# Routing stage: low parts of the experts' weights on GpSimd beside the list, four raw buffers, group counts ahead of the second bias rows

## The edit

- The subtraction for the low parts leaves VectorE and goes to GpSimd. There two of them stand ahead of the select of the last tile, nine behind it, and five more behind a wait for the last batch's products.
- `rawm` has four buffers instead of two, and a load waits for the low part four blocks back. To make room, `upper2` takes the memory of the first tiles of `both`; the select that writes it waits for VectorE's first result.
- The second layer's blocks are loaded in the order 5, 6, 7, 0, ..., 4, so that the five that share memory with the batch buffers come last.
- On TensorE the two count products stand between the first layer's bias rows and the second layer's.
- On ScalarE a rounding and a bias copy alternate, twelve times, and four roundings follow.

The diff, cut to its core:

```diff
         e2_lo = W.sb("e2_lo", [P, EXPERTS, HC, D], F32R)
+        SHARED = 5
...
-        rawm = F2.two("rawm", [P, C * HID])
+        RAWS = 4
+        rawm = [F2.sb(f"rawm{s}", [P, C * HID]) for s in range(RAWS)]
...
-        upper2 = F2.sb("upper2", [P, P])
+        upper2 = both[:, 0:P // (2 * EXPERTS), :].rearrange("p t n -> p (t n)")
...
-        loads = [(e1_hi, e1_lo, E1, n) for n in range(EXPERTS)] + [(e2_hi, e2_lo, E2, n) for n in range(EXPERTS)]
+        loads = [(e1_hi, e1_lo, E1, n) for n in range(EXPERTS)] \
+            + [(e2_hi, e2_lo, E2, (n + SHARED) % EXPERTS) for n in range(EXPERTS)]
...
                 for i, (_, _, w, n) in enumerate(loads):
-                    if i >= 2:
-                        e.wait_ge(s_lo6, i - 1)
...
+                    if i >= RAWS:
+                        e.wait_ge(s_lo6, i - RAWS + 1)
...
+                e.wait_ge(s_rt, 1)
+                e.affine_select(out=upper2, in_=ones[:, :], compare_op=ALU.is_gt, fill=0.0, base=0,
                                 pattern=[[1, P]], channel_multiplier=-1).then_inc(s_c6, 1)
...
+                def low_weights(those):
+                    for i in those:
+                        hi, lo, w, n = loads[i]
+                        e.wait_ge(s_hi6, i + 1)
+                        e.tensor_tensor(lo[:, n, :, :].rearrange("p c n -> p (c n)"), rawm[i % RAWS][:, :],
+                                        hi[:, n, :, :].rearrange("p c n -> p (c n)").bitcast(F32), ALU.subtract)\
+                            .then_inc(s_lo6, 1)
+
+                low_weights(range(2))
                 e.wait_ge(s_rt, CHOSEN)
...
+                low_weights(range(2, len(loads) - SHARED))
+                e.wait_ge(s_perm, BATCHES)
+                low_weights(range(len(loads) - SHARED, len(loads)))
...
+                bias_rows(range(EXPERTS // 2))
                 e.wait_ge(s_rt, COUNTED)
                 of_groups = totals[:, :, :].rearrange("p k g -> p (k g)")
-                e.matmul(PCT[:, 0:2 * GROUPS], upper2[:, :], of_groups, start=True, stop=True)
+                e.matmul(PCT[:, 0:2 * GROUPS], upper2, of_groups, start=True, stop=True)
                 e.matmul(PCT[:, 64:64 + 2 * GROUPS], ones[:, :], of_groups, start=True, stop=True).then_inc(s_cnt, 1)
+                bias_rows(range(EXPERTS // 2, EXPERTS // 2 + EXPERTS))
...
                 for i, (hi, _, w, n) in enumerate(loads):
...
+                    e.activation(hi[:, n, :, :].rearrange("p c n -> p (c n)"), rawm[i % RAWS][:, :], ACT.Copy)\
                         .then_inc(s_hi6, 1)
+                    if i < EXPERTS // 2 + EXPERTS:
+                        bias_rows(i)
...
-                for i, (hi, lo, w, n) in enumerate(loads):
-                    e.wait_ge(s_hi6, i + 1)
-                    e.tensor_tensor(lo[:, n, :, :].rearrange("p c n -> p (c n)"), rawm[i % 2][:, :],
-                                    hi[:, n, :, :].rearrange("p c n -> p (c n)").bitcast(F32), ALU.subtract)\
-                        .then_inc(s_lo6, 1)
```

More of the change, by code:

```diff
@@ L2021, in gps_layer_kernel @@
         PL = F2.ps("PL", [P, 2, HT, 2])
-        s_in6 = [sem(f"s_in6{s}") for s in range(2)]
+        s_in6 = [sem(f"s_in6{s}") for s in range(RAWS)]
         s_small6 = sem("s_small6")
@@ L2044, in _ @@
                 for i, (_, _, w, n) in enumerate(loads):
[L2045 to L2048 removed]
+                    if i >= RAWS:
+                        e.wait_ge(s_lo6, i - RAWS + 1)
+                    e.dma_start(rawm[i % RAWS][:, :].rearrange("p (c n) -> p c n", n=w.shape[2]),
+                                w[n].rearrange("(c p) n -> p c n", p=P)).then_inc(s_in6[i % RAWS], 16)
             @block.gpsimd
@@ L2066, in _ @@
                        allow_small_or_imprecise_dtypes=True).then_inc(s_c6, 1)
-                e.affine_select(out=upper2[:, :], in_=ones[:, :], compare_op=ALU.is_gt, fill=0.0, base=0,
+                e.wait_ge(s_rt, 1)
+                e.affine_select(out=upper2, in_=ones[:, :], compare_op=ALU.is_gt, fill=0.0, base=0,
                                 pattern=[[1, P]], channel_multiplier=-1).then_inc(s_c6, 1)
@@ L2083, in _, with bias_rows @@
                 e.wait_ge(s_c6, 13)
[L2084 to L2093, removed]
+                def bias_rows(those):
+                    for i in those:
+                        if i >= 4:
+                            e.wait_ge(s_rows6c, i - 3)
+                        if i < EXPERTS // 2:
+                            e.matmul(PBB[i % 4][:, 0:HID], row_of[:, 2 * i, :], e1b_sb[:, :], start=True, stop=True)
+                            e.matmul(PBB[i % 4][:, HID:2 * HID], row_of[:, 2 * i + 1, :], e1b_sb[:, :], start=True,
+                                     stop=True).then_inc(s_rows6, 1)
+                        else:
+                            e.matmul(PBB[i % 4][:, :], row_of[:, i - EXPERTS // 2, :], e2b_sb[:, :], start=True,
+                                     stop=True).then_inc(s_rows6, 1)
+                bias_rows(range(EXPERTS // 2))
                 e.wait_ge(s_rt, COUNTED)
                 of_groups = totals[:, :, :].rearrange("p k g -> p (k g)")
-                e.matmul(PCT[:, 0:2 * GROUPS], upper2[:, :], of_groups, start=True, stop=True)
+                e.matmul(PCT[:, 0:2 * GROUPS], upper2, of_groups, start=True, stop=True)
                 e.matmul(PCT[:, 64:64 + 2 * GROUPS], ones[:, :], of_groups, start=True, stop=True).then_inc(s_cnt, 1)
+                bias_rows(range(EXPERTS // 2, EXPERTS // 2 + EXPERTS))
                 for b in range(BATCHES):
@@ L2112, in _, with bias_rows @@
                 e.activation(prob[:, :, :], prob[:, :, :], ACT.Exp).then_inc(s_exp, 1)
-                for i in range(EXPERTS // 2 + EXPERTS):
+                def bias_rows(i):
                     e.wait_ge(s_rows6, i + 1)
```

4 lines of the change are left out of this document (2 added, 2 removed).

## What the kernel has to compute

```python
logits = xf @ Wr + br                        # 6250 x 8
probs = softmax(logits); vals, idx = top_k(probs, 2)
for each expert e:                           # W1e 512x256, W2e 256x512
    h = relu(xf @ W1e + b1e);  y = h @ W2e + b2e
    out += cw[:, e] * y                      # cw: vals where e was chosen
```

## Baseline

| what | before |
|---|---|
| median of 3 executions | 3397.6 us |
| the profiled execution, its own time | 3401.0 us |
| its span (first to last instruction) | 3399.3 us |
| routing stage in the span | 2797 to 2914 us |
| granted TensorE clock, mean over the span | 0.92 |

### One profiled run, no edit

One profiled execution on the slowest core, in us unless ns is written; L12 is line 12 of the kernel. 1 busy time (PEld: TensorE's weight loads), 2 busy tenths in 40 slices (PEclk: granted clock), 3 DMA queues, 4 the chain that ended last, 5 costly groups with the idle time before them and its releaser, 6 DMA issues. The chain is left out here.

```text
span 3399.3 us, 49751 instructions
## 1 busy us (share of the span) xinstructions
PE 2864.6 (84%) x11444; PEld 1833.4 (54%) x11445; DVE 2230.7 (66%) x3576; ACT 609.6 (18%) x1075; POOL 2261.5 (67%) x2868
## 2 busy tenths in 40 slices
PE   5869999899788749978888888888886785599898
PEld 2438888645477637753333333333332673488687
DVE  9945555566566437767777777767765666566566
ACT  1013333201111113410000000000000341333232
POOL 0077777688888847757777777777775870365565
PEclk7979999999899969989999999999999557799999
DMA  2414444456567363437777777777777761676464
GB/s 100 132 54 152 152 154 153 168 174 213 192 211 247 119 226 127 136 126 215 214 218 219 214 221 217 214 218 213 216 216 157 244 216 38 201 259 239 157 197 143
DMA packets 283764, 618.95 MB, mean 182 GB/s; under 512 B 57670, under 2 KB 62799, under 8 KB 283624
## 3 DMA queue, kind: packets, MB, share of 16 engines
q0 software_dynamic: 120416, 316.67, 31.6%
q1 hardware_dynamic: 135656, 249.51, 21.8%
q10 hardware_dynamic: 27552, 51.39, 4.2%
HBM read 461.65 MB, written 161.39 MB: 183 GB/s over the span
## 5 line engine op out<-in xcount | busy, mean ns | idle before, releaser
L212 POOL DMA_INDIRECT rec_d<-rec,to x782 | 886.0, 1133 | 229.2 <-issue 225.0
L1626 PE MATMUL PA<-gathered,onehot 128*128 128x512 f32 x1668 | 855.4, 628 | 161.9 <-DMA gathered<-y_d,from 132.8
L1597 POOL DMA_INDIRECT gathered<-y_d,from x834 | 804.6, 965 | 234.6 <-issue 200.7
L1712 DVE TENSOR_TENSOR agg<-agg,PA 128x512 f32 x834 | 572.4, 686 | 259.4 <-PE PA L1626 201.2
L1626 PEld LDWEIGHTS PA<-gathered,onehot 128*128 128x128 f32 x1668 | 275.9, 190 | 678.4 <-DVE agg L1712 383.6
L2407 DVE TENSOR_TENSOR ZLm<-PTZm,ZHm 128x512 fp32r<-128x512 f32 x112 | 77.5, 692 | 143.4 <-ACT ZHm L2385 143.4
L1699 DVE TENSOR_TENSOR onehot<-PC,row_f 128x768 f32<-128x768 f32 x139 | 132.2, 951 | 55.9 <-PE PA L1626 45.2
L2340 PE MATMUL PHm<-e_hi,ZHm 128*128 x448 | 137.7, 307 | 5.0 <-DVE ZLm L2407 4.4
L2304 POOL DMA_INDIRECT ZX<-zx_d,from_m x112 | 111.3, 994 | 28.4 <-issue 19.7
L2340 PE MATMUL PHm<-e_hi,ZLm 128*128 x448 | 126.3, 282 | 0.0
L2340 PE MATMUL PHm<-e_lo,ZHm 128*128 x448 | 126.2, 282 | 0.0
(11 more groups left out here) (448 smaller groups left out, 6700.8 us busy)
## 6 DMA issues: line engine op xcount, KB each, us to landing
Qc<-q_d SPq DMA_DIRECT2D x14, 1792.0 KB, 16.8
Kc<-k_d SPq DMA_DIRECT2D x14, 1792.0 KB, 10.7
gathered<-y_d,from POOLq DMA_INDIRECT x834, 3.8
xn_d<-XN SPq DMA_DIRECT2D x49, 256.0 KB
q_d<-Q SPq DMA_DIRECT2D x49, 256.0 KB, 2.0
k_d<-K SPq DMA_DIRECT2D x49, 256.0 KB
v_d<-V SPq DMA_DIRECT2D x49, 256.0 KB, 2.0
XNc<-xn_d ACTq DMA_DIRECT2D x49, 256.0 KB, 5.9
```

Of the source, the lines that this page charges most:

```text
L212: e.indirect_dma_start(dest, bass.IndirectOffsetOnAxis(to[s][0:rows, j:j + 1], 0), rec[s][0:rows, 2 * j:2 * j + 2], None).then_inc(scat.se ...
L1597: e.indirect_dma_start(gathered[s][j][:, :], None, y_d, bass.IndirectOffsetOnAxis(from8[s][:, j:j + 1], 0))\
L1626: e.matmul(PA[j][:, :], onehot[s][:, j, :], gathered[s][j][:, :], start=True, stop=True)\
L1712: e.tensor_tensor(rows, rows, PA[j][:, :], ALU.add).then_inc(f_add.sem, 1)
```

## Forecast, written ahead of the run

VectorE was taken to bound routing up to 2868.3, then a load, rounding and subtraction ring over two buffers; 37.6 + 42.0 + 3.8 us after 2803.8 ends it 27.1 us earlier: 3397.6 - 27.1 = 3370.5 us, range 3357 to 3385.

## Measured

The edit saved 0.69% of the run time.

The changed kernel takes 3371.29 us (median of 4), the one before 3396.94 (now of 4 runs): 25.7 us less, ratio 0.9931, interval 0.9918 to 0.9943. The forecast was 3370.5, the range 3357 to 3385.

A forecast was written before the change was run, and what follows sets the result against it.

The forecast's parts named there:

- The taking of turns: Routing stage: GpSimd subtractions and VectorE's two-input operations hold each other up for nearly their whole length, 2.35 us for each of eleven.
- The price of a subtraction: One low-part subtraction on GpSimd, 128x1024 elements: 2.35 us, bounds 1.27 and 2.54.
- The rival with 4 us and more: GpSimd subtractions far dearer: no gain at 4.04 us each, 3413 us total at 5.0; chance of slower 0.04.
- The sum: Routing stage from the first subtraction at 2803.8: 37.6 + 42.0 + 3.8 us, ending at 2887.2 instead of 2914.25.
- The third term: Routing stage: time in which neither GpSimd nor VectorE holds the other, 3.8 us.
- the second term: Routing stage: VectorE's two-input work in its list, 42.0 us.
- the first term: Routing stage: sixteen GpSimd subtractions at 2.35 us, 37.6 us.
- The counts: TensorE's count products ahead of second bias rows: 10.4 us alone, already in the sum; wait from 11.57 to about 1.2.
- the first rival: Routing stage: GpSimd and VectorE do not hold each other; 41 us gained, 3356.6; no or half a hold 0.13.
- Edits at nothing: ScalarE's alternation, four buffers, mask select's wait and wait before the last five: each hidden under other work, costing nothing.
- The sign named against the buffers: A ScalarE wait for loads in the middle of the routing stage would prove the buffers' cover wrong.
- A low clock: TensorE stays at 1.2 GHz: twelve batches lose 9 us, gain 18, total 3379.6; chance 0.07.

The follow-up runs named there:

- e2: Changed kernel with all sixteen low parts on GpSimd behind the last batch, none beside VectorE's list; stage 101.15 us, ratio to the kernel before 0.9940.
- e3: Changed kernel with each GpSimd subtraction replaced by a memset that reads nothing from SBUF; stage 70.48 us, one execution.
- e1: Kernel before with only the two count products moved ahead of the second bias rows; stage 110.89 us, ratio to the kernel before 0.9977.
- e12: Changed kernel with ScalarE's roundings five to eight ahead of the four bias copies beside them; stage 90.13 us, one execution.
- e7: Changed kernel with two raw buffers instead of four; stage 96.81 us, one execution.
- e6: Changed kernel with all sixteen low parts on VectorE behind its list, ScalarE's bias copies before its fifth rounding; stage 91.39 us, ratio to the kernel before 0.9936.
- e5: Changed kernel with all sixteen low parts on VectorE, spread over its list, ScalarE's bias copies before its fifth rounding; stage 83.10 us, ratio to before 0.9906.
- e10: e5 with two of the eight second bias rows moved back before the count products; stage 80.85 us, 3358.7 us, ratio to the kernel before 0.9886.

## Afterwards

### Why the prediction was right, point by point

- **The taking of turns** was the step on which 27 instead of 41 us hung, and it held: operations beside a subtraction took 2.0 to 4.0 us, and e2 and e3 show the two sides of it, 16 us of list lost to eleven subtractions, nothing lost up to the end of the batches when GpSimd does not read (63.94 against 64.21).
- **The price of a subtraction** was 2.35 us by the slope of two rows; 2.34 was measured, alone (e2) and in the median. The rival with 4 us and more is out.
- **The sum.** From the first low part, forecast 6.6 us into the stage and found at 5.7, the sum was 37.6 + 42.0 + 3.8 = 83.4; measured are 85.7. The subtractions account for 37.4 of it. The third term, time in which neither engine holds the other, is the one that was mis-sized: added up from the instructions of the trace, the stretches with neither a subtraction nor a two-input operation of the list are 6.1 us. Of what the term listed, the reductions, the select and gaps (1.9) took 1.5 and 0.1, and the wait in front of the last five (1.9) took 1.0. Not in it were 2.3 us at the counts, between 2811.68 and 2814.41, where VectorE waits 1.21 us and then runs small operations while GpSimd stands idle for ScalarE, and 1.2 us in which VectorE waits for products of the first two batches. The counts' wait had been called idle time that is gone; it is short, but it is in the stage.
- **Luck in the second term.** That leaves 42.2 us for VectorE's two-input work, and 42.0 is close by luck. It leaves out the 1.07 us of `tile_past`, the list's last two-input operation, which lies behind the window of the earlier trace rows, and 0.57 us of a `place_no` that the earlier first subtraction met as well; and it does not take off the 0.14 us by which a hold ends early (`is_tile`, 2828.18 plus 2.62 less its own 0.57, is 0.14 ahead of the subtraction's end at 2830.37), 1.5 us for eleven. The two errors cancel.
- **Conversions and copies** had been counted as running beside GpSimd, and were held for some 2.0 us each. This cost the sum nothing that shows: GpSimd subtracted through them at its own pace, in time that the first term has already. The SBUF — State Buffer page of the Trainium skill, section "Who interferes with whom", names copies, casts and scalar operations among those that can contend, under conditions on their operands, and these rows agree (0.17 to 2.13, 0.21 to 2.28 us). I had weighed only its sentence on whole instructions.
- **The total** met the forecast to 0.8 us (3371.29 against 3370.5), and that is luck in part: by the second timing the gain is 19.7 us. The stage gained 25.6 and 25.8 us, against 27.1.
- **The counts** came as forecast (1.2 us of wait; bias rows to 39 us, the first batch at 45). Counted alone at 10.4 us, they are worth 6.2 (e1), for the reason given under the first rival: bias rows in front of the first batch. In the changed kernel the rows end 6 us before the first batch wants TensorE; what the counts are worth there was not run.
- **Edits at nothing.** ScalarE's alternation was called hidden. It kept GpSimd waiting for 4.78 us, which I had not seen, because the order of bias copies ties the roundings to TensorE's queue; 2.3 us of that idle time, over the counts, are those that the sum lacks; e12, which fills it but opens 3.00 us later on, gains 1.1 to 1.3. The sign named against the buffers, a ScalarE wait for loads in mid-stage, did appear (0.87 to 1.48 us), but no subtraction waited for it. The four buffers were priced through GpSimd's pace; taken away there they cost 5.5 us (e7).
- **What the prediction had right by number and not by emphasis.** It put the gain down to having five subtractions behind the list instead of sixteen. e6 has all sixteen behind it, on VectorE, and is as fast. Counts ahead: 6.2 us (117.04 to 110.89). Four buffers, with loads and roundings that run ahead: 19.5 (110.89 to 91.39). The move to GpSimd on top: nothing (91.39 to 91.2 and 91.46), because the list gets 15.9 us longer (63.96 to 79.85) and the tail behind it 15.8 shorter (27.4 to 11.6). The move and the buffers stand in for each other: with the counts first, the buffers alone give 19.5 us, the move alone 14.1 (e7), both 19.4 to 19.7. The old tail was slow for its ring over two buffers, in which VectorE's 1.23 us is the smaller part beside a load of 3.8 and a rounding of 1.06.
- **The rivals.** No hold: out (e3 shows what it would have been, 70.5 with cheap memsets). A low clock: out, the batches ran at the old pace of 2.43 us from the fourth on, at a granted clock of 1.00 (2840.6 to 2867.7). No room beside the list: out, eleven were done before the first batch's products.

### What to carry to other kernels

Before work is moved from VectorE to GpSimd to run beside VectorE, look in the trace for a pair of neighbouring rows in which the one holds the other up. Where they do, add up the work of both engines and the time in which neither works, and try the cheaper engine for all of it: here spreading the subtractions over VectorE's own list (e5, e10) beat the move by 8 to 10.5 us. Where a chain of load, rounding and use is slow, count its buffers before moving its last step. When a group of products is moved in a queue, ask which later products now stand behind it: two of eight bias rows in a wait that was there anyway gave 2.3 us.

### What the runs showed of the hardware

- Two holds between VectorE and GpSimd. Against a reading subtraction, VectorE's two-input operations wait (0.57 to 2.59, 1.08 to 3.13 us); against a memset they do not (e3). The SBUF — State Buffer page of the Trainium skill, section "Who interferes with whom", says that such an operation meets only a GpSimd instruction that reads SBUF, and these rows agree. Casts and scalar conversions from SBUF wait for both: 0.21 to 2.28 us beside a subtraction, 0.21 to 0.94 beside a memset of 0.95. A copy waited for a subtraction (0.17 to 2.13); none met a memset. Reductions wait for neither (beside subtractions 0.56, and 1.96 for the pair of 1.91).
- When both engines have work queued, they take turns by instruction in the runs seen here: each of the four conversions waited for one subtraction, while the subtractions kept their pace of 2.32 us. A conversion of 1 x 112 numbers, 2.23 us, waited as long as one of 128 x 98.
- Loads of 512 KB over four buffers, passed on one per 1.7 us, land after 4.9 us in the median (e6); over two buffers, one per 2.87 us, after 3.8. The four still give more.
